# Order and queue of the first job's K stack copies in three attention stages

**Trace summary.** The page is one execution under the profiler, slowest core; times in us unless marked ns, Lnnn a source line. Parts: engine busy times, 40 slices in busy tenths (PEclk is TensorE's granted clock), DMA queues, the critical chain, the costliest instruction groups (busy, mean ns, idle before and its releaser), DMA issues.

```text
span 1211.0 us, 25342 instructions; the slowest of 8 cores (1172.8 to 1211.0 us)
## 1 busy us (share of the span) xinstructions
PE 930.6 (77%) x9861; PEld 592.0 (49%) x9861; DVE 762.0 (63%) x1538; ACT 566.2 (47%) x880; POOL 283.5 (23%) x480
## 2 busy tenths in 40 slices
PE   3368978797998999964895489999967946963868
PEld 3367974343444454453794112223257923640458
DVE  3744536878777877556544788888266465555834
ACT  2134464365554555632443067777833412431763
POOL 2344561586410100213144000000002311101100
PEclk9688988798999999975897579999967987975979
DMA  7311130221111110140002311110040024103113
GB/s 210 102 32 29 37 96 10 38 30 22 28 19 28 24 22 15 38 122 22 15 27 79 40 17 27 16 16 2 1 139 19 19 78 124 39 2 102 37 53 109
DMA packets 61783, 57.06 MB, mean 47 GB/s; under 512 B 11009, under 2 KB 45922, under 8 KB 61666
## 3 DMA queue, kind: packets, MB, share of 16 engines
q1 hardware_dynamic: 56354, 44.74, 16.1%
q0 software_dynamic: 3584, 7.35, 2.0%
q10 hardware_dynamic: 1728, 3.34, 0.9%
HBM read 33.38 MB, written 11.21 MB: 37 GB/s over the span
## 4 chain that ended last, share of the span: by engine, by line
PE 43%; DVE 27%; issue 13%; ACT 5%; SPq 5%; DMA 4%; another core or an unknown queue 1%; DVEq 1%; POOL 0%; ACTq 0%; POOLq 0%
DVE negmax L2733 15%; PE pO L1730 8%; PE banks L1695 5%; PE banks L1673 5%; PE banks L1380 3%; PE pO L1396 3%; PE pO L1744 2%; SPq L759 2%; PE banks L1653 2%; DMA QS<-max_rows 2%; PE pO L1533 1%; PE banks L1590 1%; PE banks L1520 1%; DVE XN L2208 1%
## 5 line engine op out<-in xcount | busy, mean ns | idle before, releaser
L2733 DVE TENSOR_REDUCE negmax<-banks 128x2 f32<-128x1024 f32 (+4 forms) x384 | 397.1, 1064 | 118.9 <-PE banks L1673 64.6
L2099 ACT ACTIVATE XN<-banks 128x1024 f32<-128x1024 f32 x160 | 163.5, 1027 | 91.8 <-PE banks L1653 55.6
L1673 PE MATMUL banks<-KS,QS 48*128 48x512 bf16 x704 | 135.3, 394 | 54.5 <-DVE negmax L2733 26.2
L1695 PE MATMUL banks<-QS,KS 51*128 51x512 bf16 (+3 forms) x768 | 122.9, 351 | 30.5 <-DVE negmax L2733 21.4
L2018 ACT ACTIVATE hidden<-banks,prod 128x256 f32<-128x256 f32 x196 | 80.5, 476 | 119.8 <-PE banks L1380 81.1
L1673 PEld LDWEIGHTS banks<-KS,QS 48*128 48x128 bf16 x704 | 33.7, 95 | 166.6 <-issue 104.6
L1380 PE MATMUL banks<-XSS,W1S 128*128 x436 | 93.4, 316 | 27.9 <-DVE W1S L2604 15.1
L2099 ACT ACTIVATE PT<-banks 128x1024 f32<-128x1024 f32 x80 | 82.0, 1026 | 50.0 <-PE banks L1653 30.1
L2099 ACT ACTIVATE PT_more<-banks 128x1024 f32<-128x1024 f32 x80 | 82.1, 1026 | 48.3 <-PE banks L1653 29.2
L1730 PE MATMUL pO<-XN,VJ 128*32 128x256 f32 (+1 forms) x1472 | 102.9, 359 | 0.4 <-ACT XN L2099 0.3
L1396 PE MATMUL pO<-W_all,hidden 128*128 x784 | 100.8, 283 | 2.4 <-issue 1.9
(11 more groups left out here) (326 smaller groups left out, 1531.3 us busy)
## 6 DMA issues: line engine op xcount, KB each, us to landing
W_all<-in_L_ffn_W_dram SPq DMA_DIRECT2D x48, 256.0 KB, 5.8
WR<-in_L_ffn_W_dram SPq DMA_DIRECT2D x16, 256.0 KB, 3.2
YB<-sorted_dram SPq DMA_DIRECT2D x14, 256.0 KB, 4.1
k_stack_dram<-Kp ACTq DMA_DIRECT2D x12, 272.0 KB, 4.7
KS<-k_stack_dram SPq DMA_DIRECT2D x28, 102.0 KB
KS<-Kp SPq DMA_DIRECT2D x52, 51.0 KB
QS<-Qp SPq DMA_DIRECT2D x50, 48.0 KB
token_dram<-XN SPq DMA_DIRECT2D x8, 256.0 KB, 4.6
```

Of the source, the lines that this page charges most:

```text
L1673: ins = pe.matmul(o[:, 0:w], Q[:, t * P:(t + 1) * P], K[:, WIN + at:WIN + at + w], start=True, stop=not last, skip_group_check=True)
L1695: ins = pe.matmul(o[:, x:x + count * P], K[:, WIN + kt * P:WIN + (kt + 1) * P], Q[:, q * P:(q + count) * P], start=(x == 0), stop=not caus ...
L2099: act.activation(PT[at % PT_RING], pair.rearrange("p h f -> p (h f)"), ACT.Exp, scale=SCALE).then_inc(exp_done, 1)
L2733: dve.tensor_reduce(dst, src, AX_X, ALU.max, negate=True).then_inc(a_free, 1)
```

**Starting point.**

| | before |
|---|---|
| device time, median of 3 | 1217.11 us (1213.35 to 1218.49) |
| profiled execution, its own time | 1212.85 us |
| span of its slowest core (core 5) | 1211.0 us |
| spans of cores 0 to 3 / 4 to 7 | 1172.8 to 1184.1 / 1199.2 to 1211.0 us |
| PE, DVE, ACT, POOL busy | 77%, 63%, 47%, 23% |
| chain that ended last | PE 43%, DVE 27%, issue 13%, ACT 5%, SyncE's queue 5%, DMA 4% |
| K split, full / window / quarter stage | 671.24 / 992.41 / 1090.98 us |
| first `negmax` of job 0, full / window / quarter | 678.53 / 1009.36 / 1104.39 us |
| `negmax` of job 0, its reductions together | 18.19 / 3.76 / 4.62 us |
| rows of maxima of job 0 issued | 698.74 / 1015.07 / 1110.93 us |
| a K store, from issue to landing | 3.0 to 6.0 us, median 4.7 |

**Task.**

```python
# full (stage "full") and, for a quarter of the queries, stage "quarter"
scores = jnp.einsum('bqhd,bkhd->bhqk', q, k) / jnp.sqrt(jnp.float32(dh))
attn = jax.nn.softmax(scores, axis=-1)
ctx = jnp.einsum('bhqk,bkhd->bqhd', attn, v).reshape(b, s, d)
...
# stage "window": W = 65 keys about each query
score = jnp.einsum('bhsd,bhswd->bhsw', q, k_slice) / SCALING
p = jax.nn.softmax(score, axis=-1)
attn = jnp.einsum('bhsw,bhswd->bhsd', p, v_slice)
...
x = x + 0.5 * _L1_ffn_ref(_layernorm(x, axis=-1), ...)    # full
x = x + _L1_attn_ref(_layernorm(x, axis=-1), ...)         # window
x = x + 0.5 * _L1_ffn_ref(_layernorm(x, axis=-1), ...)    # quarter
```

**Patch.** In the full, window and quarter stages job 0's K stacks are split between two queues: SyncE copies the first head's, ScalarE's queue the second head's. In the window and quarter stages SyncE's K copies now also stand ahead of the stores of Q, and ScalarE's three K copies ahead of its stores of K. The causal stage has the same instructions as before.

```diff
-        def copy(queue, mode, j, which):
+        def copy(queue, mode, j, which, heads=range(2)):
...
-            for hh in range(2):
+            for hh in heads:
...
                 sp.wait_ge(parts_ready, n.parts + 1)
                 copy(sp, mode, 0, 0)
+
+                sp.wait_ge(parts_ready, n.parts + 2)
+                copy(sp, mode, 0, 1, range(1 if mode.kind != "causal" else 2))
+                n.loads[0] += 2 * 2 * len(GROUP_ROWS)
                 if mode.stored_from < mode.jobs:
                     store(sp, mode, 0)
-
-                sp.wait_ge(parts_ready, n.parts + 2)
-                copy(sp, mode, 0, 1)
-                n.loads[0] += 2 * 2 * len(GROUP_ROWS)
-                if mode.stored_from < mode.jobs:
                     n.stored += 2 * 6 * 16
 
                     sp.wait_ge(stack_stored, n.stored)
...
             def key_stacks(mode):
 
+                if mode.kind != "causal":
+
+                    act.wait_ge(parts_ready, n.parts + 2)
+                    copy(act, mode, 0, 1, [1])
                 if mode.stored_from < mode.jobs:
-
-                    act.wait_ge(parts_ready, n.parts + 2)
                     store(act, mode, 1)
```

**Estimate beforehand.** SyncE's issuing was taken to bound the three stage starts, where TensorE and VectorE idle until job 0's K stacks land. Gains of 2 + 1.5 + 2 = 5.5 us of 1217.1 gave 1212 us, range 1206 to 1218.

**Outcome.** Run time went down by 0.54%.

The changed kernel took 1208.55 us (median of 15 runs, 1203.39 to 1218.31) beside 1214.27 us for the kernel before on the same chips (15 runs). The ratio is 0.9946, with a 95% interval from 0.9924 to 0.9967: faster by 0.54%, 4.0 to 9.2 us of 1214.

The account below looks back on a forecast made before the run.

Parts of the forecast that it names:

- The case held likeliest: Whole kernel: time within 0.5% of the kernel before, chance 0.53; faster by over 0.5% had 0.40, slower 0.07.
- The give-back: Window stage: most of job 0's 11 us earlier start is lost, as job 1 loads only after every store has landed.
- Quarter stage, 2 us: Start of quarter stage: K issued at 1093.1 instead of 1101.8, job 1's maxima near 1107.1 instead of 1109.12; 2 us gained.
- Window stage, 1.5 us: Window stage: job 1's maxima 1011.8 instead of 1013.24, job 0's rows of maxima 1011.5 instead of 1015.07; 1.5 us kept.
- Full stage, 2 us: Start of full stage: 4.28 us of K copies halves to 2.1 us, VectorE then reduces without a gap; 2 us kept.

**Why the prediction was nearly right, and where it was not.**

The prediction was 1212 us, 0.45% under the kernel before, from 2 us in the full stage, 1.5 us in the window stage and 2 us in the quarter stage. Measured were 1208.55 against 1214.27 us, 0.54% faster (0.33% to 0.76%). The direction and the range held. The case held likeliest was a change within 0.5%; the measured ratio lies just beyond that bound, and its interval spans it. Of the three terms only the quarter stage's held; the other two were too large.

**The main cause.** The kernel is faster mainly because job 1, the second job, starts 2.6 us sooner in the quarter stage, and the stage ends 2.1 us sooner for it. The change takes the stores of Q out from in front of job 0's K copies and halves the K copies on SyncE, so job 0's row maxima start 8.1 us (quarter), 11.2 us (window) and 1.5 us (full) sooner. In the window and quarter stages little of that reaches the end, because the next job then waits for its loads. Job 1's stacks come from DRAM behind the same twelve stores, which now start later: the first load leaves at 15.2 us after the K split for 13.6 (window) and at 11.25 for 10.82 (quarter). In all six kernels profiled the quarter stage's last maxima came 41.8 to 42.2 us after job 1's first. What counts is job 1's start: it came 2.6 us sooner in the quarter stage (15.53 for 18.08 us after the K split) and 0.2 us in the window stage (20.48 for 20.72), and the stages' last maxima 2.1 and 0.4 us sooner.

With the wait for the stores taken away ahead of jobs 1 and 2 (they then loaded other data), job 1 started another 2.1 us sooner in the quarter stage and its last maxima came 2.3 us sooner; in the window stage it was 1.9 us at job 1 and 1.3 us at the end. That job 1's start sets the end is shown by this. The wait itself is only a part of what is given back: 2.1 of some 5.5 us (8.1 less 2.6) in the quarter stage and 1.9 of 11.0 us (11.2 less 0.2) in the window stage. The rest is that the loads are issued behind the stores and land beside their traffic; no run took the stores themselves away.

**The give-back, said beforehand.** That most of the early start is lost to job 1's loads held. In the window stage the stores were forecast to end issuing near 1002.7 and to land near 1007; on the changed kernel's core 1, whose K split came 0.4 us earlier, SyncE ended them at 1001.91 and the first load went out at 1006.75, once the last had landed.

**Quarter stage, 2 us.** The size held: 2.1 us. Before, VectorE ran from job 0 into job 1 with no gap; now it idles 5.54 us between them.

**Window stage, 1.5 us: the step that failed most.** It took job 1's start to move from 20.8 to 19.4 us after the K split, and it came at 20.48; 0.4 us reached the end. It put VectorE's start at the landing of job 1's stacks. That landing was sized about right (19.4 us forecast; TensorE's first matmul of job 1 came at 18.9 us on the slowest core, 19.3 us in the median), but VectorE began another 1.2 us later, behind the score and mask matmuls. The prediction also held that job 0's rows of maxima would go out once SyncE was through with the loads, 19.1 us after the K split. They went at 21.5 us: TensorE executes in program order, and its first scores of job 1 stand ahead of the transpose of job 0's maxima, which were complete at 8.9 us and lay idle for twelve.

**Full stage, 2 us.** The start moved by 1.5 us, not 2.1: the three copies on ScalarE's queue took 2.82 us beside SyncE's 2.15, and the first maximum came 2.7 us after their end. Then the premise failed that VectorE reduces without a gap. In job 1 it runs gapless for seven reductions and then waits for TensorE, 0.96 and 0.75 us at a time, as long as TensorE is granted its lower clock. That clock rose at the same time in both kernels, 37.0 us after the K split before and 36.8 us after the change (medians over the cores), although job 1 had begun 1.5 us sooner. More of job 1 therefore ran at the lower clock: from its first maximum to the combining it took 22.2 us instead of 21.6. The lead fell from 1.5 to 1.0 us there, stayed so up to job 6, and fell to 0.7 us in the last job, for a reason that was not found.

The kernel with the new order but all copies on SyncE has the full stage's instructions of the kernel before and still ended that stage at 185.20 us instead of 184.32; its clock rose at 39.8 us in the median. Core by core in that kernel it goes the same way: a rise at 36.0 us goes with last maxima at 183.9 us, a rise at 42.6 us with 186.4. The four kernels that carry the full stage's change ended it at 183.4 to 183.7 us, so the gain is 0.7 to 1.6 us, by which of the two it is compared with.

**Whether order or queue does it.** The prediction took them as one. Each alone gives nothing measurable to the good: with the queue split alone the ratio was 1.0003 (0.9922 to 1.0085), with the order alone 1.0039 (1.0004 to 1.0074). With the split alone, three K copies behind six stores took 4.17 us to issue instead of 2.18, and job 0's maxima became the limit again. With the order alone, six K copies took 7.29 us beside ScalarE's stores instead of 4.28, and SyncE's stores started 5.1 us later than with the change. The Trainium skill, page "DMA: Bandwidth & Descriptors", section "Rules for kernel authors", says that spreading transfers over several issuing engines only saves the issue time, since all run on the same 16 DMA engines. The trace agrees for the copies by themselves (2.2 us for 4.3), and here the split also kept ScalarE's stores off them for that time.

**What stays open.** The stages' last maxima account for 0.7 (or 1.6) + 0.4 + 2.1 = 3.2 to 4.1 us, the measured time for 4.0 to 9.2 us. Where the rest of the median 5.7 us lies was not found. The code outside the three stage starts is the same, but the K split of the full stage alone varies by over 30 us between cores, and the stretch from the window stage's last maxima to the quarter stage's K split took anything from 39.4 to 44.2 us on the cores of the two kernels. The sum of 5.5 us thus came close to the measured median partly by luck: its window term was 1.1 us too large, and the full stage's 0.4 to 1.3 us.

**What to carry to other kernels.**

When a stall at the start of a stage is removed, look for the next event that the following work waits for, and price the gain by how far that event moves: here the second job's start, which gained 2.6 and 0.2 us where the first's gained 8.1 and 11.2. Issue small urgent transfers ahead of bulk ones on every queue that carries bulk ones, since a queue left alone with its stores slows the other's copies. In an in-order engine look for prefetched work of the next job that stands ahead of the current job's next step, as it chains both to the later of the two loads.

**What the runs showed of the hardware.**

- A store of half the partitions cost as much to issue as a whole one when both queues were storing: six of 128 KB took 7.22 us and six of 256 KB took 7.40 us. Later in the same stage, with nothing stored from the other queue, six halves took 3.86 us. The Trainium skill, page "DMA: Bandwidth & Descriptors", section "Rules for kernel authors", advises one 128-partition transfer in place of two by halves, since both halves spread over the same engines; the trace agrees that the split doesn't pay.
- A queue's issue time depends on what else is in flight: six copies of K took 4.28 us with nothing stored and 7.29 us beside ScalarE's stores. Three copies took 2.13 to 2.38 us with no stores ahead, 2.82 us on ScalarE's queue in the full stage, and 4.17 us behind stores of both queues.
- Loads that are issued while stores are in flight take longer to arrive. From the first load's issue to TensorE's first matmul of job 1 it was 4.1 us (window) and 3.6 us (quarter) when the loads waited for the stores, and 7.2 and 4.9 us when they did not (medians over the cores).
- TensorE's granted clock in the full stage was 0.50 (1.2 GHz) from the K split on, and went to 1.00 (2.4 GHz) after a run of unbroken matmuls. The rise came 36.1 to 37.2 us after the K split on seven cores of the kernel before (41.0 us on core 5), and 36.2 to 37.4 us on the eight cores of the changed one. The windows of core 0 before and of core 1 after (us, PE busy, clock, DMA share, GB/s) show either side of the rise:

```profile
670.00:675.00 5.00, 4.93 (x30) 0.50 0.33 45
675.50:684.00 8.50, 8.37 (x84) 1.00 0.11 14
```

```profile
699.90:704.90 5.00, 5.00 (x36) 0.50 0.29 43
704.90:714.50 9.60, 8.85 (x90) 0.99 0.06 8
```

At the lower clock TensorE was busy nearly without a gap and VectorE waited 0.75 us and more at a reduction; at the higher one the wait went down to 0.25 us or less. VectorE's timeline on the same two cores shows job 1's reductions from the eighth on. In the changed kernel one more of them meets the lower clock:

```profile
673.19 1.23 DVE L2733 TENSOR_REDUCE negmax<-banks 128x2 f32<-128x1024 f32 x1 [0.95 <-PE banks L1673]
675.17 10.35 DVE L2733 TENSOR_REDUCE negmax<-banks 128x2 f32<-128x1024 f32 x8 [0.76 <-PE banks L1673]
```

```profile
701.58 1.23 DVE L2734 TENSOR_REDUCE negmax<-banks 128x2 f32<-128x1024 f32 x1 [0.96 <-PE banks L1672]
703.56 1.23 DVE L2734 TENSOR_REDUCE negmax<-banks 128x2 f32<-128x1024 f32 x1 [0.75 <-PE banks L1672]
705.44 2.36 DVE L2734 TENSOR_REDUCE negmax<-banks 128x2 f32<-128x1024 f32 x2 [0.65 <-PE banks L1672]
708.04 2.36 DVE L2734 TENSOR_REDUCE negmax<-banks 128x2 f32<-128x1024 f32 x2 [0.25 <-PE banks L1672]
```
